# Attention output of a hybrid kernel: one f32 matmul, or three fp32r passes over split operands

## What was changed

The attended values are written twice: `u_hi` (fp32r) by ScalarE from PSUM, and `u_lo`, which VectorE makes by subtracting `u_hi` from the same PSUM bank. `vu_w` is held as a high and a low part, 130 columns wide instead of 129 (the last one is zero). The output is `mm3` of these. Two outputs and one query step stand at other pieces, to leave time for the subtraction. To make room in SBUF, some buffers share memory with others; this moves no work, except that one VectorE step at the end of the stage has a further wait.

```diff
-            vu_w = sb2("vu_w", [P, NH, P + 1])
+            OC = P + 2
+            vu_w = sb2("vu_w", [P, NH, 2, OC], F32R)
...
-            u_sb = sb2("u_sb", [P, 2, HALF])
+            u_hi = sb2("u_hi", [P, 2, HALF], F32R)
+            u_lo = sb2("u_lo", [P, 2, HALF], F32R)
...
-            QUERY_AT = {5: 0, 7: 1, 11: 2, 17: 3}
-            OUT_AT = {8: (0, 0), 10: (0, 1), 12: (1, 0), 14: (1, 1), 16: (2, 0), 18: (2, 1)}
+            QUERY_AT = {5: 0, 7: 1, 11: 2, 16: 3}
+            OUT_AT = {8: (0, 0), 10: (0, 1), 12: (1, 0), 14: (1, 1), 17: (2, 0), 19: (2, 1)}
...
-                            need2(pe, "u_copied", NQ * g + quarter - 1)
+                            need2(pe, "u_low", NQ * g + quarter - 1)
...
-                        pe.wait_ge(a["u_copied"], NQ * g + quarter + 1)
+                        pe.wait_ge(a["u_low"], NQ * g + quarter + 1)
                         for j in range(2):
                             q0 = (2 * j + hh) * P
-                            last = t.matmul(to[:, j * (P + 1):(j + 1) * (P + 1)], u_sb[:, quarter % 2, q0:q0 + P], vu_w[:, h, :],
-                                            start=True, stop=True)
+                            last = mm3(to[:, j * OC:(j + 1) * OC], [u_[:, quarter % 2, q0:q0 + P] for u_ in (u_hi, u_lo)],
+                                       [vu_w[:, h, k, :] for k in range(2)], True, True)
...
-                        s_.activation(u_sb[:, quarter % 2, :], bank[4 + quarter % 2][:, :], ACT.Copy).then_inc(a["u_copied"], 1)
+                        s_.activation(u_hi[:, quarter % 2, :], bank[4 + quarter % 2][:, :], ACT.Copy).then_inc(a["u_high"], 1)
...
-                        v.tensor_copy(vu_w[:, h, 0:P], bank[h % 2][:, P:2 * P]).then_inc(a["w_copied"], 1)
+                        v.tensor_copy(vu_w[:, h, 0, 0:P], bank[h % 2][:, P:2 * P]).then_inc(a["vu_high"], 1)
+                        dve.wait_ge(a["vu_high"], h + 1)
+                        v.tensor_tensor(vu_w[:, h, 1, 0:P], bank[h % 2][:, P:2 * P], vu_w[:, h, 0, 0:P].bitcast(F32), ALU.subtract
+                                        ).then_inc(a["w_copied"], 1)
...
+                    def low_u(g, quarter):
+                        dve.wait_ge(a["u_high"], NQ * g + quarter + 1)
+                        v.tensor_tensor(u_lo[:, quarter % 2, :], bank[4 + quarter % 2][:, :], u_hi[:, quarter % 2, :].bitcast(F32), ALU.subtract
+                                        ).then_inc(a["u_low"], 1)
...
+                        if p == COPY_LATE and is_pair(g - 1):
+                            low_u(g - 1, NQ - 1)
+                        if p in COPY_AT and is_pair(g):
+                            low_u(g, COPY_AT[p])
```

More of the change, by code:

```diff
@@ L54, in hybrid_kernel @@
         ident_bf = sb("ident_bf", [P, P], BF16)
-        upto = sb("upto", [P, P])
         mask_after = sb("mask_after", [P, P], BF16)
@@ L64, in hybrid_kernel @@
         EMPTY = 4
-        empty = sb("empty", [P, EMPTY, P + 4])
         until_experts = ExitStack()
@@ L113, in hybrid_kernel @@
             G = NT
+            upto = sb1("upto", [P, P])
+            empty = sb1("empty", [P, EMPTY, P + 4])
             inT = sb1("inT", [P, 584])
@@ L1072, in hybrid_kernel @@
             RF = 4
-            wuT = sb2("wuT", [P, NH, P])
-            w_raw = sb2("w_raw", [P, 2, P])
             qk_w = sb2("qk_w", [P, NH, 2, P], F32R)
-            vu_w = sb2("vu_w", [P, NH, P + 1])
+            OC = P + 2
+            vu_w = sb2("vu_w", [P, NH, 2, OC], F32R)
             bu_row = sb2("bu_row", [1, P])
@@ L1082, in hybrid_kernel @@
             pf = sb2("pf", [P, RF, HALF])
+            setup_room = pf[:, :, :].rearrange("p r c -> p (r c)")
+            wuT = setup_room[:, 0:NH * P].rearrange("p (h d) -> p h d", d=P)
+            w_raw = setup_room[:, NH * P:(NH + 2) * P].rearrange("p (k d) -> p k d", d=P)
+            bu_less = setup_room[0:1, (NH + 2) * P:(NH + 3) * P]
             phi = sb2("phi", [P, RP, HALF], F32R)
             plo = sb2("plo", [P, RP, HALF], F32R)
-            u_sb = sb2("u_sb", [P, 2, HALF])
+            u_hi = sb2("u_hi", [P, 2, HALF], F32R)
+            u_lo = sb2("u_lo", [P, 2, HALF], F32R)
             peak = sb2("peak", [P, 2, 2 * NH1, 2])
@@ L1091, in hybrid_kernel @@
             a = {n: sem(n) for n in """w_zeroed w_less wide_made diag_masked w_filled w_copied w_high vu_set bu_in xT_high xT_ready
-                scores_ready high_ready low_ready attended u_copied peak_ready peak_found peak_joined
+                scores_ready high_ready low_ready attended u_high u_low vu_high bu_made peak_ready peak_found peak_joined
                 q_filled q_high q_ready xtok_filled xtok_high xtok_ready out_ready rinv_ready out_added""".split()}
@@ L1141, in hybrid_kernel @@
             skip = sb2("skip", [P, E])
-            passed = sb2("passed", [P, NG, E])
-            leap = sb2("leap", [P, NG, E])
             row_f = sb2("row_f", [P, NG])
@@ L1148, in hybrid_kernel @@
             w2n = sb2("w2n", [P, HF])
+            passed = w1n[:, :, :].rearrange("p f c -> p (f c)")[:, 0:NG * E].rearrange("p (g e) -> p g e", e=E)
+            leap = w3n[:, :, :].rearrange("p f c -> p (f c)")[:, 0:NG * E].rearrange("p (g e) -> p g e", e=E)
             wT = sb2("wT", [P, WROW], F32R)
@@ L1657, in _ @@
                                         ).then_inc(a["w_high"], 1)
-                    v.tensor_scalar(vu_w[:, :, P:P + 1], ident[:, 0:1].unsqueeze(1).to_broadcast([P, NH, 1]), -1.0, None, ALU.mult)
+                    v.tensor_scalar(vu_w[:, :, 0, P:P + 1], ident[:, 0:1].unsqueeze(1).to_broadcast([P, NH, 1]), -1.0, None, ALU.mult)
+                    v.memset(vu_w[:, :, 0, P + 1:OC].bitcast(F32), 0.0)
+                    v.memset(vu_w[:, :, 1, P:OC].bitcast(F32), 0.0)
                     v.memset(ahead_wide[:, 0:HALF - P], 0.0)
@@ L1663, in _ @@
                     dve.wait_ge(a["wide_made"], 1)
-                    v.tensor_scalar(vu_w[0:1, 0, 0:P], bu_row[:, :], -1.0, None, ALU.mult).then_inc(a["vu_set"], 1)
+                    v.tensor_scalar(bu_less, bu_row[:, :], -1.0, None, ALU.mult).then_inc(a["bu_made"], 1)
+                    dve.wait_ge(a["bu_made"], 1)
+                    v.tensor_copy(vu_w[0:1, 0, 0, 0:P], bu_less).then_inc(a["bu_made"], 1)
+                    dve.wait_ge(a["bu_made"], 2)
+                    v.tensor_tensor(vu_w[0:1, 0, 1, 0:P], bu_less, vu_w[0:1, 0, 0, 0:P].bitcast(F32), ALU.subtract).then_inc(a["vu_set"], 1)
                     def turned_inputs(b, part):
@@ L1725, in add_output @@
                         n = 2 * NQ * g + 2 * quarter + hh
-                        source = SIDE["out", g, quarter, hh][:, 0:2 * (P + 1)].rearrange("p (j c) -> p j c", c=P + 1)
+                        source = SIDE["out", g, quarter, hh][:, 0:2 * OC].rearrange("p (j c) -> p j c", c=OC)
                         dve.wait_ge(a["out_ready"], n + 1)
@@ L1969, in _ @@
                     dve.wait_ge(r["counts_ready"], 1)
+                    dve.wait_ge(r["wT_made"], 3 * E)
                     total = bank[3][:, 0:E]
```

## The computation

```python
dot = jnp.einsum('bhqe,bhke->bhqk', queries, keys) / jnp.sqrt(jnp.float32(e))
dot = jnp.where(causal, dot, jnp.float32(-jnp.inf))
attn = jax.nn.softmax(dot, axis=-1)
out = jnp.einsum('bhqk,bhke->bqhe', attn, values).reshape(b, t, h * e)
return out @ Wu.T + bu
```

## Where the time went without the edit

| | before |
|---|---|
| time, median of 3 runs | 2306.99 us (2303.27 to 2307.36) |
| span of the profiled execution | 2304.0 us |
| TensorE busy over the span | 2113.4 us (92%), 11,828 matmul records |
| VectorE busy | 1663.2 us (72%) |
| ScalarE busy | 1297.6 us (56%) |
| GpSimd busy | 1525.8 us (66%) |
| 715 to 1935 us: TensorE, VectorE, ScalarE, GpSimd busy | 1194.17, 942.14, 790.58, 878.97 us of 1220 |
| 715 to 1935 us: granted clock | 0.99 |

### Profiler output for the unedited kernel

One profiled execution on the slowest core, in us unless ns is written; L12 is line 12 of the kernel. 1 busy time (PEld: TensorE's weight loads), 2 busy tenths in 40 slices (PEclk: granted clock), 3 DMA queues, 4 the chain that ended last, 5 costly groups with the idle time before them and its releaser, 6 DMA issues. The chain is left out here.

```text
span 2304.0 us, 39775 instructions
## 1 busy us (share of the span) xinstructions
PE 2113.4 (92%) x11828; PEld 1717.4 (75%) x11828; DVE 1663.2 (72%) x4276; ACT 1297.6 (56%) x2671; POOL 1525.8 (66%) x1446
## 2 busy tenths in 40 slices
PE   4699999999978999999999999999999994899993
PEld 2366666666756888888888888888888883788883
DVE  3789988898757777877877778778877784344444
ACT  3667676666414666666666666666666662333331
POOL 2678778877723666686785876867868767355551
PEclk9988999898968999999999999999999996999995
DMA  1960000000000001010010100100101001555545
GB/s 42 388 222 10 10 10 1 10 1 1 19 19 10 2 2 26 1 44 3 7 39 1 39 7 4 42 2 10 37 1 40 6 5 50 191 197 194 194 164 219
DMA packets 135401, 130.93 MB, mean 57 GB/s; under 512 B 82885, under 2 KB 101359, under 8 KB 135190
## 3 DMA queue, kind: packets, MB, share of 16 engines
q1 hardware_dynamic: 124950, 107.12, 15.2%
q0 software_dynamic: 9088, 17.07, 2.2%
q10 hardware_dynamic: 1152, 4.19, 0.4%
HBM read 64.78 MB, written 65.10 MB: 56 GB/s over the span
## 5 line engine op out<-in xcount | busy, mean ns | idle before, releaser
L1295 POOL TENSOR_TENSOR plo<-pf,phi 128x512 fp32r<-128x512 f32 (+1 forms) x640 | 751.9, 1186 | 339.0 <-ACT phi L1541 308.2
L1539 ACT ACTIVATE pf<-psum 128x512 f32<-128x512 f32 (+1 forms) x640 | 357.1, 558 | 411.5 <-PE psum L1372 309.3
L1541 ACT ACTIVATE phi<-psum 128x512 fp32r<-128x512 f32 (+1 forms) x640 | 355.1, 555 | 0.0
L1702 DVE CUSTOM_DVE_ANT_0 psum<-psum,ahead_wide 128x128 f32<-128x128 f32 (+3 forms) x512 | 246.8, 503 | 69.3 <-PE psum L1425 64.9
L1370 PE MATMUL psum<-phi,x_tok 128*128 128x512 f32 (+1 forms) x640 | 265.8, 415 | 2.9 <-POOL plo L1295 2.9
L2042 POOL DMA_INDIRECT chosen<-yg,xg x156 | 153.5, 984 | 152.8 <-DVE yg L2154 114.6
L1425 PE MATMUL psum<-xT,qT 128*128 128x512 f32 (+3 forms) x768 | 244.8, 347 | 4.2 <-DVE peak L1702 3.4
L1370 PE MATMUL psum<-qT,xT 128*128 128x512 f32 (+1 forms) x640 | 237.7, 371 | 2.0 <-ACT phi L1541 1.2
L1372 PE MATMUL psum<-phi,x_tok 128*128 128x512 f32 (+1 forms) x640 | 237.7, 371 | 0.0
L1371 PE MATMUL psum<-plo,x_tok 128*128 128x512 f32 (+1 forms) x640 | 237.7, 371 | 0.0
L1371 PE MATMUL psum<-qT,xT 128*128 128x512 f32 (+1 forms) x640 | 236.5, 369 | 0.0
(11 more groups left out here) (304 smaller groups left out, 5234.1 us busy)
## 6 DMA issues: line engine op xcount, KB each, us to landing
wg<-turned_w SPq DMA_DIRECT2D x39, 874.0 KB
routed<-empty SPq DMA_DIRECT2D x1, 34056.0 KB, 95.6
xg<-routed SPq DMA_DIRECT2D x39, 264.0 KB
qT<-nmax SPq DMA_DIRECT2D x512, 0.5 KB
y<-chosen SPq DMA_DIRECT2D x8, 1024.0 KB, 10.3
turned_w<-wT SPq DMA_DIRECT2D x8, 874.0 KB, 4.4
x_in_sb<-in_x SPq DMA_DIRECT2D x8, 512.0 KB, 3.4
out<-o_st ACTq DMA_DIRECT2D x8, 512.0 KB, 5.4
```

The lines of the kernel that those rows point to most:

```text
L1295: g_.tensor_tensor(plo[:, T % RP, 0:n], pf[:, T % RF, 0:n], phi[:, T % RP, 0:n].bitcast(F32), ALU.subtract).then_inc(a["low_ready"], 1)
L1539: s_.activation(pf[:, T % RF, 0:n], bank[T % RS][:, 0:n], ACT.Exp)
L1541: s_.activation(phi[:, T % RP, 0:n], bank[T % RS][:, 0:n], ACT.Exp).then_inc(a["high_ready"], 1)
L1702: last = v.tensor_tensor_reduce(out=source[:, col:col + n], in0=source[:, col:col + n], in1=ahead_wide[:, HALF - n:HALF], scale=1.0, scala ...
```

## Timing with the edit

The kernel now needs 4.2% more time.

| | before | changed |
|---|---|---|
| time, median | 2305.73 us (2303.27 to 2307.36, 4 runs) | 2402.59 us (2399.36 to 2405.93, 4 runs) |
| ratio, 95% interval | | 1.0416 (1.0399 to 1.0433) |
| span of the profiled execution | 2304.0 us | 2397.8 us |
| TensorE busy, matmul records | 2113.4 us, 11,828 | 2184.2 us, 12,340 |
| VectorE busy | 1663.2 us | 1744.3 us |

What follows compares the result with a forecast made beforehand. The prediction took TensorE, nearly never idle in the attention stage, to set the pace. It summed 2307 us, 56 for extra steps, 5 for new waits and 3 for setup to 2371 us, range 2335 to 2390.

Steps and rivals of the forecast that it cites:

- A step of fp32r costs 0.11 us, not its streaming time (0.054 us): Attention-stage output calls: each 130-column fp32r step was claimed to cost about 0.11 us, a floor set by its weight load.
- 56 us for two more steps in 256 calls: Attention-stage output calls on TensorE: six steps cost 0.66 us in place of 0.44, adding 56 us over 256 calls.
- 3 us ahead of the stage for the low parts of the weights: Setup ahead of the attention stage: making the weights' low parts and the bias was claimed to add 3 us.
- 5 us of new TensorE waits, because VectorE has room for 88 us of subtractions: Attention stage: VectorE has room for 128 subtractions of 0.69 us; outputs waiting for ScalarE, then VectorE, add 5 us.
- The rival that I gave: Output calls: short fp32r matmuls run at streaming rate, 0.36 us a call, 20 us off, ending at 2290 us; faster 0.16.

## Looking back

### Why the prediction was wrong

I forecast 2371 us, 2335 to 2390, and 2402.6 us were measured. The direction was right, and the cause that I put first, the extra steps of TensorE, was one of two.

- **A step of fp32r costs 0.11 us, not its streaming time (0.054 us): right.** In the changed kernel the six weight loads of an output call start 0.11 us apart and the call takes 0.67 us, where four f32 records took 0.44 us. The ground for it was thin: I had inferred it from the average record lengths of short fp32r matmuls in the kernel before (288 and 252 ns), although a record's length is not what a step takes.
- **56 us for two more steps in 256 calls: somewhat high.** With the three passes alone and no subtraction the kernel took 2357.2 us, 51.6 us more than before, of which 43.9 us lie in the attention stage and 5.9 us ahead of it, where the start of the stage varies by some 6 us from one profiled execution to the next; with the passes undone and the subtraction kept it took 2349.8 us, 52.8 us less than the changed kernel. Some of the steps fall into time in which TensorE had waited before.
- **3 us ahead of the stage for the low parts of the weights: not shown.** The attention stage grew by 89.5 of the 96.9 us. Between the two profiled executions 0.8 us lie ahead of it, well within the 6 us by which its start varies, and 3.5 us behind it, where the forecast had nothing. That the two together are near the term is chance; the remaining 3 us are the difference between spans and medians, and their cause is open.
- **5 us of new TensorE waits, because VectorE has room for 88 us of subtractions: this step failed.** The subtraction costs some 42 us. Putting the 128 subtractions back into the kernel with passes alone, with a result that nobody read, raised it from 2357.2 to 2399.0 us, and its attention stage from 1242.9 to 1287.3 us. Over the whole stage VectorE did have room (942 of 1220 us busy). But nearly all of the loss, 6.04 us in each of seven images, falls in one of an image's four groups of two heads, where VectorE also does the short steps that choose the experts: in the kernel before it was already busy for 6.66 of 7 us there.

**The main cause of the measured outcome** is thus two terms of nearly equal weight. About 52 us (44 of them within the attention stage) come because TensorE, which sets the pace, does six steps of 0.11 us where it did four. About 42 us (44.5 within the stage) come because VectorE runs its instructions in the program's order and the subtraction delays what stands behind it. The added 0.69 us there does not cost 0.69 us. In the kernel with the subtraction that nobody read, two steps behind it are pushed under GpSimd's running instructions and grow from 0.22 us to 1.10 and 1.19 us, the peak search behind them frees TensorE's bank late, TensorE idles for 3.4 us at a stretch, and the granted clock is at 1.2 GHz for 6.8 us. The same happens a second time in the group, for 1.25 of the 6.04 us, where a copy within SBUF grows from 0.42 to 1.29 us. In the changed kernel itself the first such wait is booked on the output (1.8 us for `u_lo`) and a second of 1.4 us on the peak search; moving that output and the next one piece later only moved the wait, and cost 10.8 us more. That the loss comes from where the low part is subtracted in VectorE's order, and does not need the output to wait for it, is shown by the kernel in which no output waited. Moving the steps that choose the experts to other places in that order, with the same instructions, took 17.6 us off the changed kernel (measured on another chip, where the kernel before took 2.3 us more) and left some 24 us of its stage above that of the passes alone. That GpSimd's running instruction is what stretches the steps is argued from the timelines, where each stretched step lies under one and ends with it or up to 0.3 us behind it; it was not tried with GpSimd's work taken away.

The rival that I gave (short fp32r matmuls at 0.06 us a step, 2290 us) is refuted by the spacing of 0.11 us.

### What to carry to other kernels

Count a matmul with a short moving side by its weight load: six passes of 130 columns took 0.67 us where the two f32 matmuls they replace, four records, took 0.44 us. Splitting can pay only where the moving side is longer: at 256 columns f32 records start 0.22 us apart and fp32r passes 0.12 us, so by an estimate from these two matmuls make 0.88 us and six passes 0.72 us. When work is added to an engine that runs its instructions in order, look at its busiest few microseconds and at what stands behind the new instruction, not at its share of a stage. And try such a placement in both kernels: the respread order that helped the changed kernel by 17.6 us hurt the one before by 11.9 us.

### What the hardware showed that I had not expected

- Short VectorE instructions with two SBUF inputs, 0.22 us alone, took 1.10 to 1.24 us under a running GpSimd instruction that reads SBUF, and ended within 0.1 us of its end. A copy of 128x512 within SBUF, with one input and 0.42 us alone, took 1.29 us in such a place, while a VectorE subtraction of 128x512 with one input in PSUM kept its 0.68 to 0.69 us throughout.
- Around an idle time of TensorE of 3.4 us the granted clock was at 0.50 for 6.8 us. In the changed kernel, with waits of 1.8 and 1.4 us some 3 us apart, it was at 0.50 for 3.4 us (6.8 us in the first of the seven images). In the kernel before, with waits of at most 1.0 us in the steady part of the stage, and in its spread order, with waits of up to 1.6 us, it stayed at 1.00.
